# Corner products of an attention kernel: three bf16 parts at full width instead of f32 blocks, and jobs dealt out evenly

**Trace summary.** One profiled execution on the slowest core, in us unless ns is written; L12 is line 12 of the kernel. 1 busy time (PEld: TensorE's weight loads), 2 busy tenths in 40 slices (PEclk: granted clock), 3 DMA queues, 4 the chain that ended last, 5 costly groups with the idle time before them and its releaser, 6 DMA issues. The chain is left out here.

```text
span 2778.7 us, 55011 instructions
## 1 busy us (share of the span) xinstructions
PE 2477.2 (89%) x17240; PEld 1152.2 (41%) x17240; DVE 1797.3 (65%) x4873; ACT 1319.8 (47%) x1541; POOL 486.4 (18%) x892
## 2 busy tenths in 40 slices
PE   4838999999999999999999999899999669989998
PEld 2412333433433343343334334333433346656666
DVE  3848887877777777777877777887786142432123
ACT  2512655455456545555654555565456422342222
POOL 1550211111122112111211121112122120001000
PEclk8966999999999999999999999999999879999999
DMA  4883223333422342442233234333321240001000
GB/s 159 273 235 88 59 63 79 79 79 85 85 64 66 77 81 52 99 91 68 65 81 78 53 69 106 78 69 76 82 51 44 50 132 16 8 23 61 8 8 16
DMA packets 391606, 212.23 MB, mean 76 GB/s; under 512 B 179319, under 2 KB 380539, under 8 KB 391291
## 3 DMA queue, kind: packets, MB, share of 16 engines
q1 hardware_dynamic: 299930, 167.31, 25.4%
q10 hardware_dynamic: 91360, 41.05, 5.6%
HBM read 124.83 MB, written 83.02 MB: 75 GB/s over the span
## 5 line engine op out<-in xcount | busy, mean ns | idle before, releaser
L1034 DVE TENSOR_REDUCE mx<-sc_ps 128x1 f32<-128x512 f32 (+5 forms) x2368 | 1260.1, 570 | 397.1 <-PE sc_ps L810 380.9
L937 ACT ACTIVATE pr<-st_ps 128x1024 f32<-128x1024 f32 x1024 | 1003.7, 1022 | 801.8 <-PE st_ps L830 453.6
L810 PE MATMUL sc_ps<-ks,qs 96*128 96x512 bf16 (+3 forms) x2432 | 718.8, 361 | 58.7 <-DVE on L1069 17.1
L830 PE MATMUL st_ps<-qs,ks 99*128 99x512 bf16 (+3 forms) x2304 | 621.3, 350 | 26.4 <-issue 18.2
L856 PE MATMUL o_ps<-pr,vs 128*32 128x512 f32 (+4 forms) x5120 | 557.5, 525 | 0.4 <-ACT pr L937 0.4
L986 POOL COPY pw<-pr 32x128 f32<-32x128 f32 (+3 forms) x752 | 230.0, 306 | 1259.4 <-ACT pr L937 1163.9
L810 PEld LDWEIGHTS sc_ps<-ks,qs 96*128 96x128 bf16 x2432 | 195.6, 98 | 571.9 <-DVE mx L1034 222.3
L830 PEld LDWEIGHTS st_ps<-qs,ks 99*128 99x128 bf16 x2304 | 215.4, 100 | 222.3 <-ACT pr L937 69.4
L1423 PE MATMUL hp_ps<-x1t,w1s 128*128 128x512 f32 x512 | 231.0, 604 | 21.6 <-ACT hid L1499 17.5
L1499 ACT ACTIVATE hid<-hp_ps,b1s 128x512 f32<-128x512 f32 x128 | 86.1, 686 | 273.9 <-PE hp_ps L1423 273.7
L1437 PE MATMUL op_ps<-w2s,hid 128*128 128x256 f32 x960 | 212.7, 383 | 0.0
(11 more groups left out here) (148 smaller groups left out, 1363.3 us busy)
## 6 DMA issues: line engine op xcount, KB each, us to landing
near<-skewed_rows SPq DMA_DIRECT2D x32, 1280.0 KB, 7.5
skewed_rows<-band_rows ACTq DMA_DIRECT2D x98, 220.5 KB, 2.8
skewed_rows<-band_rows ACTq DMA_DIRECT2D x117, 147.0 KB, 2.1
k_parts<-parts SPq DMA_DIRECT2D x64, 192.0 KB, 3.4
qs<-q_parts SPq DMA_DIRECT2D x192, 64.0 KB, 2.4
ks<-k_parts SPq DMA_DIRECT2D x144, 64.0 KB, 2.3
ks<-k_parts SPq DMA_DIRECT2D x48, 192.0 KB, 6.6
v_ones<-vst SPq DMA_DIRECT2D x64, 136.0 KB, 2.2
```

The costliest lines, as they stand in the source:

```text
L810: mm = pe.matmul(bank[:, a - lo:e - lo], qs[0:KR, qc, h, q0:q0 + P], ks[0:KR, kind, h, a:e], start=(i == 0), stop=True, skip_group_check=True)
L830: mm = pe.matmul(st[:, h, a - CH * qc:e - CH * qc], ks[:, kind, h, P * kt:P * kt + P], qs[:, qc, h, a - CH * qc:e - CH * qc], start=(i == ...
L937: act.activation(pr[:, n % PRB, 2 * pair:2 * pair + 2, :], st[:, 2 * pair:2 * pair + 2, :], ACT.Exp).then_inc(s_exp, 1)
L1034: ins = dve.tensor_reduce(mx[:, row, place:place + 1], bank[:, a:e], AX.X, ALU.max)
```

**Old kernel.**

| | us |
|---|---|
| kernel before, median of 3 | 2776.26 (2772.62 to 2783.86) |
| the profiled execution's own time | 2780.79 |
| its span | 2778.7 |
| TensorE busy | 2477.2 (89%) |
| VectorE busy | 1797.3 (65%) |
| ScalarE busy | 1319.8 (47%) |
| GpSimd busy | 486.4 (18%) |

**Task.**

```python
idx = jnp.clip(pos[None, :] - pos[:, None], -MAX_REL, MAX_REL) + MAX_REL   # MAX_REL = 20
attn1 = jnp.einsum('bhqd,bhkd->bhqk', q, k)
attn2 = jnp.einsum('bhqd,qkd->bhqk', q, rel_k[idx])
attn = softmax((attn1 + attn2) / scale)
w1 = jnp.einsum('bhqk,bhkd->bhqd', attn, v)
w2 = jnp.einsum('bhqk,qkd->bhqd', attn, rel_v[idx])
```

**Change tried.** The corners are loaded with their queries on partitions, three copies one above the other (96 partitions). VectorE transposes all 32 by 32 blocks of a chunk in one instruction, in `turn_corners`, ahead of the first job that needs `near`. GpSimd splits them in three bf16 parts, in `split_corners`, one part for each copy, in step 11 of the chunk before. TensorE then adds a corner with one bf16 product 96 rows deep and 128 wide, with `pick` as weights, which places it in its 32 rows and sums the parts. `plan` no longer takes numbers of jobs by hand: it deals the jobs of a chunk out to the 16 steps by weights.

```diff
+        side = sb("side", [HP * PARTS, 2, HG * TPC, HP], F32)
+        corner = sb("corner", [HP * PARTS, 2, HG * TPC, HP], F32)
+        cparts = sb("cparts", [HP * PARTS, 2, 2, HG * TPC, HP], BF16)
+        pick = sb("pick", [HP * PARTS, 2, P], BF16)
...
+        def weight(job):
+            if job[0] == "m":
+                return 7 if row_pieces(job[2], job[4])[1] is None else 11
+            return {"d": 2, "w": 11, "t": 17, "r": 6}[job[0]]
+
+        def plan(*runs):
             jobs = [(o, at + i, job) for o, at, js in runs for i, job in enumerate(js)]
-            steps = []
-            for i in range(QT):
-                k = counts[min(i, len(counts) - 1)]
-                if 1 < len(jobs) <= k and jobs[-1][2][0] == "r":
-                    k = len(jobs) - 1
-                steps.append([jobs.pop(0) for _ in range(min(k, len(jobs)))])
-            assert not jobs, jobs
+            total, done = sum(weight(j[2]) for j in jobs), 0
+            steps = [[] for _ in range(QT)]
+            for one in jobs:
+                steps[min(done * QT // total, QT - 1)].append(one)
+                done += weight(one[2])
             return steps
...
+                if last or qc:
+                    hold(s_corner, val(go, QC, qc))
+                for j in range(PARTS):
+                    sp.dma_start(side[HP * j:HP * j + HP, 0, :, :],
+                                 bass.AP(edge.tensor, edge.offset, [[SIDE, HP], [P * SIDE, HG * TPC], [1, HP]])).then_inc(s_side, 16)
+                    sp.dma_start(side[HP * j:HP * j + HP, 1, :, :],
+                                 bass.AP(skew.tensor, o + (P - HP) * PITCH + P, [[PITCH, HP], [SPAN, HG * TPC], [1, HP]])
+                                 ).then_inc(s_side, 16)
...
-                    pe.wait_ge(s_side[qc % 2], val(go, 16 * QC, 32 * (qc // 2 + 1)))
+                    pe.wait_ge(s_split, val(go, 4 * QC, 4 * (qc + 1)))
...
-                for h in (2 * pair, 2 * pair + 1):
-                    for qt, rows, place, pick in ((kt + 1, P - HP, 0, 0), (kt - 1, 0, P - HP, P - HP)):
-                        if TPC * qc <= qt < TPC * (qc + 1):
-                            place += P * qt - CH * qc
-                            mm = pe.matmul(st[rows:rows + HP, h, place:place + HP], side[:, qc % 2, TPC * h + qt - TPC * qc, :],
-                                           ident[:, pick:pick + HP], start=False, stop=True, skip_group_check=True,
-                                           tile_position=(0, rows))
+                for edge, qt in enumerate((kt + 1, kt - 1)):
+                    if TPC * qc <= qt < TPC * (qc + 1):
+                        place = P * qt - CH * qc + edge * (P - HP)
+                        for h in (2 * pair, 2 * pair + 1):
+                            mm = pe.matmul(st[:, h, place:place + HP], pick[:, edge, :],
+                                           cparts[:, qc % 2, edge, TPC * h + qt - TPC * qc, :],
+                                           start=False, stop=True, skip_group_check=True)
...
+            def split_corners(go, qc):
+                done = [val(go, 4 * QC, 4 * qc + i + 1) for i in range(4)]
+                parts = cparts[:, qc % 2, :, :, :]
+                pool.wait_ge(s_corner, val(go, QC, qc + 1))
...
+                pool.tensor_copy(parts, corner[:, :, :, :]).then_inc(s_split, 1)
...
+                pool.tensor_tensor(corner[0:2 * HP, :, :, :], corner[0:2 * HP, :, :, :], parts[0:2 * HP], ALU.subtract
+                                   ).then_inc(s_split, 1)
...
+                pool.tensor_copy(parts[0:2 * HP], corner[0:2 * HP, :, :, :]).then_inc(s_split, 1)
...
+                pool.tensor_tensor(parts[rows], corner[rows, :, :, :], parts[rows], ALU.subtract).then_inc(s_split, 1)
...
+                    if i == 11 and following:
+                        split_corners(*following)
...
+            def turn_corners(go, qc):
+                dve.wait_ge(s_side, val(go, SIDES * QC, SIDES * (qc + 1)))
+                wait(dve, s_split, val(go, 4 * QC, 4 * qc))
+                dve.transpose(corner[:, :, :, :].rearrange("p e x q -> p (e x q)"),
+                              side[:, :, :, :].rearrange("p e x k -> p (e x k)")).then_inc(s_corner, 1)
...
                     if job == NEXT[qc]:
+                        turn_corners(go, qc)
                         dve.wait_ge(s_near[qc % 2], val(go, 16 * QC, 32 * (qc // 2 + 1)))
```

More of the change, by code:

```diff
@@ L453, in attention @@
         near = sb("near", [P, 2, HG * TPC, WIN], F32)
-        side = sb("side", [P, 2, HG * TPC, HP], F32)
+        side = sb("side", [HP * PARTS, 2, HG * TPC, HP], F32)
+        corner = sb("corner", [HP * PARTS, 2, HG * TPC, HP], F32)
+        cparts = sb("cparts", [HP * PARTS, 2, 2, HG * TPC, HP], BF16)
+        pick = sb("pick", [HP * PARTS, 2, P], BF16)
         band_rows = sb("band_rows", [P, 2, 3, RW], F32)
@@ L480, in attention @@
         s_near = [sem(f"near_loaded{i}") for i in range(2)]
-        s_side = [sem(f"side_loaded{i}") for i in range(2)]
+        s_side, s_corner, s_split, s_pick = sem("side_loaded"), sem("corner_turned"), sem("corner_split"), sem("pick_ready")
+        SIDES = 16 * 2 * PARTS
         s_wrote = [sem(f"rows_written{i}") for i in range(2)]
@@ L561, in attention @@
         LATE = EARLY + 72
-        def plan(counts, *runs):
-            jobs = [(o, at + i, job) for o, at, js in runs for i, job in enumerate(js)]
-            steps = []
-            for i in range(QT):
-                k = counts[min(i, len(counts) - 1)]
-                if 1 < len(jobs) <= k and jobs[-1][2][0] == "r":
-                    k = len(jobs) - 1
-                steps.append([jobs.pop(0) for _ in range(min(k, len(jobs)))])
-            assert not jobs, jobs
-            return steps
[L577 to L582, removed]
+        def weight(job):
[3 more added lines that the diff above has]
+        def plan(*runs):
+            jobs = [(o, at + i, job) for o, at, js in runs for i, job in enumerate(js)]
+            total, done = sum(weight(j[2]) for j in jobs), 0
[3 more added lines that the diff above has]
+                done += weight(one[2])
+            return steps
+        PLAN_B = plan((0, AT_B + K1, JB[K1:]), (0, AT_C, JC[:EARLY]))
+        PLAN_B0 = plan((0, AT_B + len(JWT), JB0), (0, AT_C, JC[:EARLY]))
+        PLAN_C1 = plan((0, AT_C + EARLY, JC[EARLY:LATE]))
+        PLAN_C2 = plan((0, AT_C + LATE, JC[LATE:]), (1, AT_A, JA[:AHEAD]))
+        PLAN_C2_END = plan((0, AT_C + LATE, JC[LATE:]))
+        PLAN_A = plan((1, AT_A + AHEAD, JA[AHEAD:]), (1, AT_B, JB[:K1]))
         NONE = [[] for _ in range(QT)]
@@ L888, in _ @@
                 run_job((0, 0), job, NR0 + i)
-            pe.wait_ge(s_ones, 7)
+            pe.wait_ge(s_ones, 5)
+            pe.wait_ge(s_pick, 1 + 2 * PARTS)
             chunk((0, 0), 0, PLAN_B0)
@@ L963, in _ @@
                     pool.sem_inc(s_seen, 1)
-            for i, first in enumerate((HP, 2 * HP)):
-                pool.memset(side[first:first + HP, :, :, :], 0.0).then_inc(s_ones, 1)
-                pool.wait_ge(s_ones, 6 + i)
-                pool.sem_inc(s_seen, 1)
-            pool.sem_inc(s_pw, 1)
+            pool.memset(pick[:, :, :], 0.0).then_inc(s_pick, 1)
+            pool.wait_ge(s_pick, 1)
+            pool.sem_inc(s_seen, 1)
+            for j in range(PARTS):
+                for edge, place in ((0, P - HP), (1, 0)):
+                    rows = slice(HP * j, HP * j + HP)
+                    pool.tensor_copy(pick[rows, edge, place:place + HP], t["identb"][rows, rows]).then_inc(s_pick, 1)
+                    pool.wait_ge(s_pick, 2 * j + edge + 2)
+                    pool.sem_inc(s_seen, 1)
+            pool.sem_inc(s_pw, 1)
+            def split_corners(go, qc):
+                done = [val(go, 4 * QC, 4 * qc + i + 1) for i in range(4)]
+                parts = cparts[:, qc % 2, :, :, :]
+                pool.wait_ge(s_corner, val(go, QC, qc + 1))
+                pool.sem_inc(s_seen, 1)
+                pool.tensor_copy(parts, corner[:, :, :, :]).then_inc(s_split, 1)
+                pool.wait_ge(s_split, done[0])
+                pool.sem_inc(s_seen, 1)
+                pool.tensor_tensor(corner[0:2 * HP, :, :, :], corner[0:2 * HP, :, :, :], parts[0:2 * HP], ALU.subtract
+                                   ).then_inc(s_split, 1)
+                pool.wait_ge(s_split, done[1])
+                pool.sem_inc(s_seen, 1)
+                pool.tensor_copy(parts[0:2 * HP], corner[0:2 * HP, :, :, :]).then_inc(s_split, 1)
+                pool.wait_ge(s_split, done[2])
+                pool.sem_inc(s_seen, 1)
+                rows = slice(HP, 2 * HP)
+                pool.tensor_tensor(parts[rows], corner[rows, :, :, :], parts[rows], ALU.subtract).then_inc(s_split, 1)
+                pool.wait_ge(s_split, done[3])
+                pool.sem_inc(s_seen, 1)
             def take_off(go, qc):
@@ L989, in band, with chunk @@
                     pool.sem_inc(s_seen, 1)
-            def chunk(go, qc):
```

(17 more changed lines are left out.)

**Predicted.** TensorE was taken to set attention's pace, busy 280.5 of 300 us, until VectorE takes over. From 2776 us, 62 us for the corners and 10 us net for even steps came off: about 2705 us, range 2660 to 2755.

**Outcome.** Slower: a run takes 3.8% more time than it did.

The changed kernel takes 2880.3 us (median of 4, 2875.0 to 2890.0) against 2774.4 us of the kernel before in the same runs: a ratio of 1.038, 95% interval 1.034 to 1.042, some 106 us slower. GpSimd's work grew as intended (busy 687.7 us against 486.4). TensorE's fell a little (2464.5 against 2477.2). All of the loss lies in attention: the last corner product starts at 2274.5 us, against 2171.2 before.

A forecast was written before the change was run, and what follows sets the result against it.

The forecast's parts named there:

- both fit off the path: Per chunk in attention, VectorE's transpose of about 1.4 us and GpSimd's split of 7 us were to delay nothing.
- TensorE's clock as it was: In attention, TensorE's granted clock was read as 0.99 from the profile of the kernel before.
- the even deal: Jobs spread evenly over a chunk's steps were to shorten waits, 10 us net after added waits for banks.
- The cheaper corners: In attention, 960 bf16 products at 0.06 us were to replace some 120 us of corner groups, freeing about 62 us.
- What leaves TensorE there shortens the kernel: In attention, work taken off TensorE was to shorten the kernel until VectorE, at 77%, takes over; about 62 us.
- The rival that was named: GpSimd waits in step 11, stalling ScalarE and TensorE 3 to 5 us a chunk: about 2820 us; chance of slower 0.09.

**Why the prediction was wrong.**

2705 us (2660 to 2755) was predicted and 2880 us measured.

**The main cause: GpSimd's split of the corners holds up VectorE at the end of a chunk.** The prediction said that the transpose on VectorE and the split on GpSimd "both fit off the path", since a split in step 11 ends before the next chunk asks for its result. Their sizes were about right (1.24 us against 1.4 for the transpose, 6.3 against 7 us for the four operations of the split), and the split does end in time. But it runs while VectorE closes the chunk with two casts of 16 elements, which do not proceed beside GpSimd's operations: they took 703 and 1175 ns on average against 175 and 174 before, and TensorE waits for them, 2.5 us a chunk against 1.4 (4.06 us in the longest case). With the split moved from step 11 to step 8 and nothing else changed, the casts took 0.17 us again and the kernel 2801.5 us; against the kernel before beside it that is a loss of 0.6% in place of 3.8%, 89 us less. With the jobs dealt by the old numbers the same move took the kernel from 2859.8 to 2776.4 us, 3.0%. So the collision is about four fifths of the 106 us lost. The prediction had asked when the result is needed, and not what stands still while it is made.

**A wait costs more than its length.** The prediction took TensorE's clock as it was, 0.99 of full speed. The waits grew, and behind a long one TensorE went on at half clock, with eight products with v in 1.94 us in place of 1.06. Time at half clock in attention rose from 61 to 266 us. If work at half clock takes twice the time, the 205 us more cost at most 102 us. This is no further loss: it is a part of what the collision and the even deal cost.

**The even deal was priced with the wrong sign.** It was to take 10 us off. Alone on the kernel before it costs 2.2%, 62 us; with the new corners 0.9 to 1.0%. Alone it lengthens TensorE's gap at the loop's end from 2.5 to 5.4 us and lets jobs reach keys while these load (25.9 us of waits in all, none before). What of this sets the cost is open: with the old deal in the last chunk of the loop alone the gap at the branch fell to 2.5 us, but a second gap opened behind it, and the kernel was slower by some 19 us.

**The cheaper corners were right, and undersized.** A corner group cost 0.34 us; it was to cost about half of that and costs 0.06 us with one edge or 0.10 us with two. TensorE is relieved of 93 us, not 62.

**That this relief shortens the kernel was the other step that failed.** "What leaves TensorE there shortens the kernel" was read from busy shares of 94% (TensorE) and 77% (VectorE). With the corner products left out altogether, 120 us of TensorE, the kernel before gained 44 us: TensorE then waits more for banks that VectorE has not emptied and for keys, and runs more at half clock. With the split in step 8 and the old deal, so that neither the collision nor the even deal is left, the change took 2776.4 us, 0.2% or 6 us below the kernel before. Three things in the traces could fill the 38 us between these two gains. The new corner products still take 26 us of TensorE. A second gap at the loop's end, which the kernel before does not have, comes to 17.1 us. And TensorE waits 26.8 us for banks with window jobs (the score blocks near the diagonal), against 3.9 before and 12.8 with the corner products left out; 33 of these 67 waits, 16.7 us, end within 3 us behind one of VectorE's transposes (one runs from 778.30 to 779.53 us, and a wait of 0.69 us ends at 780.25). How the 38 us divide among them was not shown.

**The rival that was named** had GpSimd wait for a late corner and hold up the copies of the band, at 3 to 5 us a chunk. The size fits (106 us over 32 chunks are 3.3 us each), the way does not: GpSimd never waited for a corner in these chunks (in the one shown the split starts 0.33 us behind a band copy), and ScalarE's wait for those copies fell, from 80.4 to 54.2 us.

One slip besides: attention was taken to end at 2010 us; it ends near 2190, and a chunk lasts some 61 us and not 54. Nothing hung on it.

**What to carry to other kernels.**

Before giving work to GpSimd, look at which VectorE instructions run in the same microseconds, and above all whether a short one among them has TensorE waiting on it; that GpSimd is idle 80% of the time does not make its work free at that moment. A busy share of 90% and more does not say that relief is worth its length: leave the work out once, and see what the kernel gains, before building a cheaper form of it. Price a new wait of TensorE with what the clock takes behind it.

**What the runs showed of the hardware.**

- A cast that takes 0.17 us on VectorE took 2.05 us beside a GpSimd operation of 2.11 us, and ended within 0.04 us of it.
- Narrow f32 products (32 by 32 out) cost TensorE twice: 0.24 us for a group, and 0.10 us more for the full-width product ahead of it (0.26 us in place of 0.16). Full-width bf16 products of 32 columns with their own weights follow each other in 0.025 to 0.03 us.
- TensorE stands still for 2.1 to 2.7 us behind the branch of the loop even when it waits for no engine, and for 5 to 6.7 us where the last chunk of the loop has the even deal. With the new corners and the old deal there, a second gap of 1.9 to 4.3 us opens shortly behind the first. In the changed kernel the 1280 KB load of `near` was issued at 834.44 us, TensorE's last product before the branch started at 835.47 and its next at 842.64, about when that load had landed (7.5 us after its issue). That the instructions come by DMA and queue behind it is argued, not shown. The Trainium skill, "Runtime: NRT & Kernel Launch", section "Instruction fetch mechanics", says that a taken branch outside the window of loaded code waits for a DMA; the place of the gaps agrees with it, and no run here shows the fetch itself.
